# Extra TensorE products that nobody reads, placed ahead of TensorE's waits in five attention stages

**Trace summary.** How to read it: one execution, slowest core, us unless ns; L and a number is a source line. 1 busy time by engine, 2 the same in 40 slices (tenths; PEclk the granted TensorE clock), 3 DMA queues, 4 the chain that set the end, 5 groups by cost and what they waited for, 6 DMA issues and landing times. The chain is left out here.

```text
span 3387.9 us, 43036 instructions
## 1 busy us (share of the span) xinstructions
PE 2214.3 (65%) x16276; PEld 1568.0 (46%) x16276; DVE 1896.3 (56%) x4548; ACT 822.7 (24%) x1723; POOL 15.5 (0%) x20
## 2 busy tenths in 40 slices
PE   4666628839696978345537776985455646467857
PEld 4666516635343444333424334863334333355636
DVE  2332464465454453643464434569798988965356
ACT  0221211103342524001112222233232323122113
POOL 1000000000000000000000000000000000000000
PEclk8666655555775757555555556985656565676558
DMA  2000020000000000000000000000000000000000
GB/s 69 31 31 31 1 45 0 0 0 1 0 0 0 0 0 0 0 0 0 0 0 1 0 0 0 1 1 1 1 0 0 0 0 0 0 1 1 0 0 8
DMA packets 9779, 19.39 MB, mean 6 GB/s; under 512 B 7050, under 2 KB 8289, under 8 KB 8999
## 3 DMA queue, kind: packets, MB, share of 16 engines
q1 hardware_dynamic: 9138, 17.63, 1.8%
q0 software_dynamic: 512, 0.03, 0.0%
HBM read 16.48 MB, written 1.18 MB: 5 GB/s over the span
## 5 line engine op out<-in xcount | busy, mean ns | idle before, releaser
L1509 DVE SCALAR_TENSOR_TENSOR l2a_score<-l2a_keys,l2a_q,l2a_score 128x160 f32<-128x160 f32 (+17 forms) x1080 | 484.5, 530 | 17.9 <-ACT l2a_score L1583 17.9
L1659 PE MATMUL ps<-l2a_diagonal,l2a_weight 128*128 128x128 f32 (+3 forms) x400 | 103.5, 410 | 291.9 <-ACT l2a_diagonal L1557 291.9
L536 DVE TENSOR_REDUCE l0f_att_neg_max<-ps 96x1 f32<-96x384 f32 (+5 forms) x384 | 179.0, 500 | 141.1 <-PE ps L415 139.6
L1659 PEld LDWEIGHTS ps<-l2a_diagonal,l2a_weight 128*128 128x128 f32 (+3 forms) x400 | 73.4, 263 | 316.9 <-ACT l2a_diagonal L1557 310.1
L507 ACT ACTIVATE l0f_att_probs_t<-ps 96x384 f32<-96x384 f32 x336 | 157.2, 486 | 198.0 <-PE ps L434 142.5
L410 PE MATMUL ps<-l0f_att_kT,l0f_att_qT 96*96 96x512 bf16 (+5 forms) x448 | 150.5, 386 | 29.9 <-DVE l0f_att_neg_max L536 15.9
L434 PE MATMUL ps<-l0f_att_qT,l0f_att_kT 99*96 99x384 bf16 x336 | 141.2, 437 | 10.3 <-ACT l0f_att_probs_t L507 9.9
L1670 PE MATMUL ps<-l2a_vo,l2a_weightT 128*32 128x64 f32 (+3 forms) x1600 | 136.9, 264 | 0.0
L1670 PEld LDWEIGHTS ps<-l2a_vo,l2a_weightT 128*32 128x32 f32 (+3 forms) x1600 | 123.7, 139 | 15.3 <-issue 12.2
L415 PE MATMUL ps<-mask,ident 96*96 96x96 bf16 (+2 forms) x560 | 124.9, 253 | 0.0
L410 PEld LDWEIGHTS ps<-l0f_att_kT,l0f_att_qT 96*96 96x96 bf16 x448 | 60.9, 143 | 107.9 <-DVE l0f_att_neg_max L536 74.1
(11 more groups left out here) (622 smaller groups left out, 4834.9 us busy)
## 6 DMA issues: line engine op xcount, KB each, us to landing
fno_mixw<-in_fw_mix SPq DMA_DIRECT2D x4, 2304.0 KB, 7.8
txt_weights<-in_pack_up SPq DMA_DIRECT2D x2, 1294.0 KB, 11.8
pack_w<-in_pack_w SPq DMA_DIRECT2D x1, 672.0 KB, 4.4
pack_w96b<-in_pack_w96b SPq DMA_DIRECT2D x1, 576.0 KB
h_all<-h_tokens SPq DMA_DIRECT2D x1, 576.0 KB, 4.5
out<-h_all SPq DMA_DIRECT2D x1, 576.0 KB, 4.5
h_tokens<-txt_emb SPq DMA_DIRECT2D x4, 128.0 KB, 3.8
pack_w<-in_pack_w SPq DMA_DIRECT2D x1, 507.0 KB, 6.1
```

The lines of the kernel that those rows point to most:

```text
L536: dve.tensor_reduce(self.neg_max[:, t % 2, m:m + 1], s, AX.X, ALU.max, negate=True).then_inc(self.max_ready, 1)
L1509: alternate(dve.scalar_tensor_tensor(part(score, i, t), keys[:, d, 0:R * (t + 1)], q[:, t, d:d + 1], part(score, i, t), ALU.add, ALU.max))
L1659: mm = pe.matmul(dst[0:r, k, :], weight[:, i % 4, 128 * k:128 * k + r], diagonal[:, i % 2, :], start=True, stop=True)
```

**Starting point.**

| What | Before |
|---|---|
| Time, median of 3 runs | 3387.31 us (3386.36 to 3393.51) |
| The profiled execution's own time | 3389.73 us |
| Its span, first to last instruction | 3387.9 us |
| TensorE (PE) busy | 2214.3 us, 65% of the span, 16276 products |
| TensorE weight loads (PEld) busy | 1568.0 us, 46% |
| VectorE (DVE) busy | 1896.3 us, 56% |
| ScalarE (ACT) busy | 822.7 us, 24% |
| Mean granted TensorE clock | 0.611 of full speed |

**Task.**

```python
# layer 0 attention (stage l0a) and layer 3 attention (l3a): plain softmax attention, f32
attn = softmax(einsum('bnc,bmc->bnm', q, k) + rel_bias) * scale      # l0a; l3a has no bias
out = einsum('bnm,bmc->bnc', attn, v)
# layer 0 "ffn" (l0f): 4 key heads with 4 query experts each, causal
scores = einsum('bnesd,bntd->bnest', q, k) * d ** 0.5 + causal
qkv = einsum('bnest,bntd->bnesd', softmax(scores), v)
# layer 1 attention (l1a): causal linear attention
kv_sum = cumsum(einsum('btd,bte->btde', k, v), axis=1)
num = einsum('btd,btde->bte', q, kv_sum)
# layer 1 "ffn" (l1f): 4 query heads over 2 key heads, causal softmax
scores = einsum('bhtd,bhsd->bhts', q, k) / sqrt(HD)
...
h = h + _L3_attn_ref(_layernorm(h, axis=-1), ...)
```

**Modification.** A helper `fill` issues `n` products of the bf16 identity: 32 columns of it as the weights, 480 columns streamed, written to partitions 96 to 127 of one bank, with no semaphore. Nothing reads them. They are put ahead of waits of TensorE. In `tensor_stacks` the `ident` is the same bf16 identity.

```diff
+def fill(pe, ps, ident16, bank, n):
+    for _ in range(n):
+        pe.matmul(ps[96:128, bank, 0:5 * Q], ident16[:, 0:32], wide(ident16[:, :].unsqueeze(1), [Q, 5, Q]),
+                  start=True, stop=True)
 class Attention:
-    def tensor(self, pe, ident):
+    def tensor(self, pe, ident, ident16):
...
                 t, m = self.units[i]
+                fill(pe, self.ps, ident16, 7, 2)
                 pe.wait_ge(self.probs_ready, i + 1)
...
                 t, m = self.units[i]
+                fill(pe, self.ps, ident16, 7, 2)
                 pe.wait_ge(self.turned_copied, i + 1)
 class SplitAttention:
     def tensor_stacks(self, pe):
+        fill(pe, self.ps, self.ident, 5, 16)
         for i, load in enumerate(self.loads):
+            fill(pe, self.ps, self.ident, 5, 12 if i == T else 1)
...
         def scores(t, m):
             i = M * t + m
+            if t == 0:
+                fill(pe, self.ps, self.ident, 5, 2)
...
         def turned_scores(j):
             t, k, g = self.steps[j]
+            if G == 2:
+                fill(pe, self.ps, self.ident, 5, 1)
# l1a
+                    fill(pe, ps, ident16, 7, 6)
                     pe.wait_ge(vector_done, 1)
                     turn(pe, 0, x).then_inc(tensor_done, 1)
+                    fill(pe, ps, ident16, 7, 3)
                     pe.wait_ge(vector_done, 2)
...
+                    fill(pe, ps, ident16, 7, 40)
                     pe.wait_ge(vector_done, 4)
                     turn(pe, 0, qk[:, :, 0, :]).then_inc(tensor_done, 1)
                     turn(pe, 5, qk[:, :, 1, :]).then_inc(tensor_done, 1)
+                    fill(pe, ps, ident16, 7, 4)
                     pe.wait_ge(vector_done, 6)
...
+                    fill(pe, ps, ident16, 7, 12)
                     pe.wait_ge(vector_done, 7)
# l0a and l3a
+                    fill(pe, ps, ident16, 7, 6)
                     pe.wait_ge(vector_done, 1)
...
+                    fill(pe, ps, ident16, 7, 3)
                     pe.wait_ge(vector_done, 2)
...
+                    fill(pe, ps, ident16, 7, 4)
                     pe.wait_ge(vector_done, 3)
                     pe.wait_ge(scalar_done, 2)
-                    att.tensor(pe, ident)
+                    att.tensor(pe, ident, ident16)
```

**Forecast.** TensorE was taken to bound long parts of five stages at half clock. Gain 315 us, less 120 for fills on the path and 50 for stretches before the clock rises and other engines' chains: about 145 us less, 3240 us, range 3110 to 3380.

**Outcome.** Change in run time: +7.3%.

The changed kernel takes 3631.92 us (median of 4 runs, 3622.76 to 3664.82) against 3386.84 us before (4 runs). The ratio is 1.0732 with a 95% interval of 1.0694 to 1.0771: 7.3% slower. The profiled execution took 3622.76 us.

The account below looks back on a forecast made before the run.

Parts of the forecast that it names:

- the clock rises early and stays: TensorE-bound half-clock work, about 700 us over five stages: fills keep the clock up, taking up to 45% off, 315 us.
- one pass of l0f: Evidence for full clock's gain: 19 products in 4 us at 0.50 with TensorE saturated, 34 at 1.00.
- the rival: l3a's nearly back-to-back f32 products stay at 0.50, so a full queue may not raise the clock; 3590 us, slower 0.20.
- The cost: 1220 fills in l0a, l3a, l0f, l1a, l1f: 244 us at full clock, 120 us of it on the path.
- The bound: TensorE bounds long parts of the five stages at half clock, granted 0.50; in l3a busy 33.71 of 40 us.
- the strongest way to a slower kernel: Clock stays at half: 1220 fills cost 488 us, some 200 of them on the path, 3590 us; chance of slower 0.20.

**Why the prediction was wrong.**

**The main cause.** The kernel became slower because fills were put into work that TensorE bound already, at half clock, and they did not raise the clock there. The 360 fills in the steady steps of l0a, l3a and l1f, of 1220 in all, made up 144 of the 226 us that the five stages lost on balance. One step of l3a went from 5.20 to 7.28 us, with no idle time in either, and l0a and l3a together cost 117 us more in their 8 passes. With the fills of the steady steps alone taken out of l0a, l3a and l1f, those three stages gave back these 144 us, l0f took 35 us more with its code unchanged, and the kernel took 3514.34 us instead of 3631.92. The rest of the loss is in the fills at the head of the passes of l0a, l3a and l1f (59 us) and in l0f (40 us), less the 16 us that l1a gained.

**The step that failed** was that the clock rises early and stays, which was to take 315 us off. The granted clock stayed 0.50 through all of l0a and l3a though in their steps TensorE had no idle time (2.00 of every 2.00 us in l3a). That claim was inferred from one pass of l0f, where the clock had risen under a saturated TensorE; that l3a had already run from 3142 to 3160 us without a gap at 0.50, in the same trace, was seen and given to the rival. Three times as many fills in the steps of l0a and l3a left the clock at 0.50, and the kernel took 3794.07 us. Put into a wait of l1a, a burst of f32 products with 120 columns raised it some 6 us after its start. A burst of 10.4 us of short f32 products behind wide weight loads left it at 0.50 with TensorE recorded just as busy; they have the shape of l3a's value products, which take 2.00 of the 5.20 us of its step. So missing work is not what kept the clock low, and a queue without gaps is not enough to raise it: what the products are counts too. Which products hold it down in l3a's steps stays open. The likeness points at the value products, but in the kernel before, the experts' stage of layer 1 ran at 1.00 with 46% of its time in f32 products of 64 columns behind 96 columns of weights, and l3a's own products were not changed in any run. The Trainium skill says in "TensorE: Matmul & The Clock Gate", Part 1, that the gate follows how busy the engine has been recently. The bursts of long products agree, with the clock at 1.00 behind them; the short ones, 2.00 of 2.00 us busy at 0.50, show that the busy time of the profile is not the measure it goes by.

**The cost** was put at 244 us for 1220 fills at 0.2 us, half of it on the path. The count was right. But fills ran at half clock for the most part and were recorded with 468.7 us, 0.38 us each, and the steps had no waits to hide them in. In the steps each cost 0.52 us of the path ((7.28 - 5.20) / 4), since the product group behind a pair of fills also took longer. Ahead of the steps the 13 fills at the head of a pass of l0a cost another 3.4 us (48.5 us a pass with the fills of the steps taken out, against 45.1 without any). With fills of 96 columns instead of 480, 38% of the added time of a step was left.

**The bound** was read rightly: TensorE bound the stages at half clock, except l1a, where it waits for VectorE for 11.07 us of a pass. From that it follows at once that a fill in them is paid in full unless the clock rises, and this was the strongest way to a slower kernel, named with 3590 us. It was what happened, and its time was 42 us short; the forecast of 3240 us and its range of 3110 to 3380 us missed.

**l1a** was the one stage where the idea held. Its burst of 40 fills, 11.4 us, stands in a wait that was 11.07 us before, the clock rose from 0.50 to 1.00 in it, the work behind it ran at 1.00, and a pass went from 41.6 to 37.6 us. With the fills in l1a alone the kernel took 0.9951 of the time before.

**l0f and l1f.** In l0f the clock did go up, from 0.66 to 0.75 over three passes, and the pass still became 10 us longer, with 77 fills more in it. Five kernels with these fills took 160.5 to 169.2 us a pass, two without them 150.4 and 147.8. With fills of 96 columns the clock was 0.64 and the pass 161.2 us: there the cheaper fills and the lower clock came out even. In l1f it rose for 17 us at the head of the pass and fell back, and the 42 fills in the steps then cost at half clock: a pass took 98.6 us with them, 85.1 without them and 77.3 without any fill.

**What to carry to other kernels.**

Before filling TensorE's waits to raise its clock, look whether there are waits: where its timeline has no idle time and the clock is 0.50, more products add their own time unless the clock rises, and in these steps neither two nor six at a place raised it. Whether other shapes of the real products would was not tried. Put fills only where a wait of another engine is longer than the burst, size the burst to end before the wait does, and read the gain from what stands behind it. Try one stage at a time; here one of five paid, and all together hid it.

**What the runs showed of the hardware that was not expected.**

- A recorded busy share of 1 does not by itself raise the clock. 10.4 us of f32 products with 64 columns behind weights of 96 by 96 stayed at 0.50; 11.4 us with 120 f32 columns behind weights of 96 by 32 rose to 1.00 on the way. A mixture with such short products can still run at 1.00, as the experts' stage of layer 1 did with 46% of its time in them. In l1a the clock fell from 1.00 to 0.50 while 21 f32 products of 65 columns ran back to back.
- A fill of 96 columns in l3a's steps cost 0.135 us and one of 480 columns 0.455 us, to the start of what follows; the next product group, behind its own weight load, took another 0.12 to 0.15 us more than without a fill ahead.
- Unchanged code can move with the clock: l0f with the same fills took 160.5, 169.2, 165.1, 160.6 and 165.1 us a pass in five kernels that differ only elsewhere, with a mean clock of 0.75, 0.69, 0.73, 0.75 and 0.72 over three passes. What moves the clock there is not shown. A difference of under 9 us a pass of l0f is no evidence for or against a change.
